# Attention block: the riding feed-forward's up products on half the rows each, two at once, with the query products of two heads moved behind a head's scores

## The chip, the cores and the metric

The program runs on one core of one Trainium2 chip. The metric is the device time of one execution in microseconds (us). The engines are TensorE (PE for its products, PEld for its weight loads), VectorE (DVE), ScalarE (ACT), GpSimd (POOL) and SyncE (SP). Each takes its instructions in the order in which the program gives them, and they wait for one another through semaphores.

## What is computed

Token ids of 64 sequences of 200 tokens are looked up in a table of 64 features, layer-normed, and taken through two layers of a Fourier filter and a feed-forward net. Then come a sigmoid attention of 8 heads and a mixture of 8 experts, each added to its input. What matters here is the second layer's feed-forward net and the attention:

```python
h = jax.nn.gelu(jnp.einsum('bsh,hf->bsf', x, d1_w[l]) + d1_b[l], approximate=False)
h = jnp.einsum('bsf,fh->bsh', h, d2_w[l]) + d2_b[l]
x = _ln(h + x, iln_w[l], iln_b[l])
...
qkt = jnp.einsum('bifh,bjfh->bijh', q, k)
attn = jax.nn.sigmoid(qkt * SCALE)
wv = jnp.einsum('bijh,bjfh->bifh', attn, v)
out = jax.nn.relu(wv.reshape(b * s, f * h) @ Wo)
```

The feed-forward net goes from 64 features up to 256 (`d1_w`, the up product), through a gelu, and down to 64 again (`d2_w`).

## The kernel before

The sequences lie in SBUF as tiles of 100 tokens with 64 features. Eight tiles make a group (16 groups), and four tiles, that is two sequences, make a pair (32 pairs). A block of the program handles the attention of all pairs. One pass of its loop, `main(g)` at L1222 for TensorE, L1085 for ScalarE and L951 for VectorE, handles the two pairs of a group: b = 0 and b = 1, eight heads h each. The first two passes and the last two are written out, and the twelve between are a hardware loop.

For each pair of heads `query` (L1140) makes the queries of two heads in the PSUM bank PTT (64 partitions each). ScalarE copies each head's half to f16 (`query_high`, L1045), and VectorE stores what the rounding left (`query_low`, L892 to L898). The next `query` waits until VectorE is done with both heads (semaphore a_tlow), since there is one bank PTT. `scores` (L1180) multiplies them with the tokens, 16 products a head, into one of two banks PS, `tanh` (L1065) on ScalarE reads these, and `mix` (L1200) multiplies the result with the values into PO. `relu` (L1072) closes a pair on ScalarE; `transpose_out` (L1209) and `constant` (L1193) turn its result. `transpose_in` (L1123), `high` (L1038), `low` (L883) and `values` (L1132) prepare the next pair.

Beside the attention rides the second layer's feed-forward net of the group that stands two further on (`AHEAD`), for the first 14 passes. Its steps have numbers k, eight for b = 0 and eight for b = 1, and `along` (L854) puts step k of pass g behind the attention's work of that head on each engine. TensorE (L1148) transposes the normed tokens at k = 8 into the bank PF, makes one of four up products at each of k = 9, 10, 11 and 12, the down products at k = 14 and the transposes back at k = 16. ScalarE (L1050) scales the transposed tokens at k = 8 (x_XT) and takes the gelu of one up product at each of k = 9 to 12. There is one bank PF, so each up product waits for the gelu of the one before.

An up product covers 4 x 100 tokens of one parity (even or odd tiles) and 128 of the 256 features. x_XT holds the 64 features of the even tiles in partitions 0 to 63 and those of the odd tiles in 64 to 127. D1Z holds the weights for parity 0 in the upper 64 rows and zeros in the lower, and the other way round for parity 1, so that a product over all 128 rows takes one parity only. `halves` (L1112) splits a product into two, by columns of the weights:

```python
for lo in range(0, m, HID):
    hi = min(lo + HID, m)
    last = nc.tensor.matmul(out[lo:hi], w[:, lo:hi], x, **flags)
```

In the profile a product over f32 operands stands as two matmul records, so one up product, with its two halves, stands as four. A record's shape 128*64 means weights of 128 rows and 64 columns. The order on TensorE in the section that the change touches, b = 1, is:

```
h=0: query(heads 2,3)  scores(0)  values  k=8  scores(1)  mix(last pair's 6,7)  k=9
h=2: query(heads 4,5)  scores(2)  transpose_out  constant  k=10  scores(3)  mix(0,1)  k=11
h=4: query(heads 6,7)  scores(4)  transpose_in  k=12  scores(5)  mix(2,3)  values
h=6: query(next pair's 0,1)  scores(6)  values  k=14  scores(7)  mix(4,5)  values
```

On ScalarE a head has query_high, tanh, then square (h = 1) or high (h = 4), then the feed-forward's step, then relu (h = 1). On VectorE head h = 4 has query_low(6), h = 5 has low and then query_low(7).

Of the kernel before, what the change touches and what calls it, by code (L numbers as in the profile page):

```python
# [9 lines left out]
ACT = mybir.ActivationFunctionType  # L10
# [4 lines left out]
HID = 64  # L15
DFF = 256
HEADS = 8
# [3 lines left out]
P = 128  # L21
# [4 lines left out]
NC = GT // 2 * S  # L26
# [56 lines left out]
def build(nc, x, emb, pos, ln0_w, ln0_b, cw, fln_w, fln_b, d1_w, d1_b, d2_w, d2_b, iln_w, iln_b,  # L83
# [5 lines left out]
    def sem(name):  # L89
        if name not in names:  # L90
            names[name] = ctx.enter_context(nc.semaphore(name))
        return names[name]
# [7 lines left out]
    with ctx:  # L100
# [6 lines left out]
        D1Z = sb(ctx, "D1Z", [P, LAYERS, 2, DFF])  # L107
# [695 lines left out]
        with ExitStack() as st:  # L803
# [27 lines left out]
            def exists(p):  # L831
                return not isinstance(p, int) or 0 <= p < PAIRS
# [17 lines left out]
            def fed(g):  # L850

                return not isinstance(g, int) or 0 <= g < GROUPS - AHEAD

            def along(step, g, k):  # L854

                if fed(g):
                    step(g, k)
                if fed(g - 1):
                    step(g - 1, 2 * HEADS + k)
# [170 lines left out]
            @block.scalar  # L1030
            def _(act):
                expert_square, expert_high = expert_norm_scalar(act, (PF, PTT))

                def square(p, b):
                    act.wait_ge(sem("a_cen"), p + 1)
                    nc.scalar.activation(SQ[b][:], CEN[b][:], ACT.Square, scale=HID ** -0.5).then_inc(sem("a_sq"), 1)

                def high(p, b):  # L1038
                    act.wait_ge(sem("a_xt"), p + 1)
                    for bb in range(2):  # L1040
                        cols = slice(bb * SEQ, (bb + 1) * SEQ)
                        nc.scalar.activation(H2[b][:, cols], PT[:, cols], ACT.Identity,
                                             accum_out=XS[b][:, bb:bb + 1]).then_inc(sem("a_h2"), 1)

                def query_high(pair, h):  # L1045
                    own = slice((h % 2) * HID, (h % 2 + 1) * HID)
                    act.wait_ge(sem("a_t"), pair + 1)
                    nc.scalar.copy(TS[h // 2 % 2][own, h % 2, :], PTT[own, 0:NC]).then_inc(sem("a_tcast"), 1)  # L1048

                def feed_forward(g, k):  # L1050
                    if k in (3, 18):
                        i = k // 18
                        act.wait_ge(sem(f"x_cen{i}"), g + 1)
                        nc.scalar.activation(fSQ[:, i], fCEN[:, i], ACT.Square, scale=HID ** -0.5).then_inc(sem(f"x_sq{i}"), 1)
                    if k == 8:
                        act.wait_ge(sem("x_xt"), g + 1)
                        nc.scalar.activation(fXT[:], PF[:, 0:NC], ACT.Identity, bias=FB[:, L1:L1 + 1],
                                             scale=FW[:, L1:L1 + 1]).then_inc(sem("x_xt_sb"), 1)
                    if 9 <= k <= 12:
                        i = k - 9  # L1060
                        act.wait_ge(sem("x_h"), 4 * g + i + 1)
                        nc.scalar.activation(fG[:, i, :], PF[:, 0:NC], ACT.Gelu,
                                             bias=D1B[:, L1, i % 2:i % 2 + 1]).then_inc(sem("x_g"), 1)

                def tanh(n, k):  # L1065
                    act.wait_ge(sem("a_s"), n + 1)
                    if not isinstance(n, int) or n >= 4:
                        act.wait_ge(sem("a_av"), n - 3)
                    nc.scalar.activation(AT[k][:], PS[k % 2][0:S, :, 0:NC], ACT.Tanh,  # L1069
                                         scale=SC[0:S, 0:1]).then_inc(sem("a_tanh"), 1)  # L1070

                def relu(p, b):  # L1072
                    act.wait_ge(sem("a_av"), (p + 1) * HEADS)
                    if late(p):
                        act.wait_ge(sem("a_ot"), p - 1)
                    act.wait_ge(sem("a_cb"), p + 1)
                    nc.scalar.activation(RO[b][:], PO[:, 0:SEQ], ACT.Relu, bias=CB[b][:], scale=SC[:, 1:2]).then_inc(sem("a_relu"), 1)

                def begin():
                    square(0, 0)  # L1080
                    high(0, 0)
                    query_high(0, 0)
                    query_high(0, 1)

                def main(g):  # L1085
                    for b in range(2):
                        p = 2 * g + b
                        nxt, nb = p + 1, 1 - b
                        for h in range(HEADS):
                            n = p * HEADS + h  # L1090
                            if h < HEADS - 2 or exists(nxt):
                                query_high(p * (HEADS // 2) + h // 2 + 1, (h + 2) % HEADS)
                            tanh(n, h % 4)
                            if exists(nxt):
                                if h == 1:
                                    square(nxt, nb)
                                if h == 4:
                                    high(nxt, nb)
                            along(feed_forward, g, b * HEADS + h)
                            if h == 1 and exists(p - 1):  # L1100
                                relu(p - 1, nb)
                            if last_pair(p) and h == 2:
                                expert_square(0, 0)
                grouped(act, begin, main)
                relu(PAIRS - 1, (PAIRS - 1) % 2)
                expert_high(0, 0)

            @block.tensor
            def _(pe):
                expert_transpose = expert_norm_tensor(pe, (PF, PTT))  # L1110

                def halves(out, w, x, m, **flags):  # L1112
# [4 lines that stand above are left out]
                    return last  # L1117
# [30 lines left out]
                def feed_forward(g, k):  # L1148

                    if k == 8:  # L1150
                        pe.wait_ge(sem("x_norm0"), g + 1)
                        if not first(g):
                            pe.wait_ge(sem("x_cen1"), g)
                        for p in range(GT // 2):
                            last = turn_halves(PF[:, p * S:(p + 1) * S],
                                               fXN[:, 2 * p:2 * p + 2, :].rearrange("s t h -> s (t h)"), P, EYE[0:S, 0:S])
                        last.then_inc(sem("x_xt"), 1)
                    if 9 <= k <= 12:
                        i = k - 9
                        if i == 0:  # L1160
                            pe.wait_ge(sem("x_xt_sb"), g + 1)
                        else:
                            pe.wait_ge(sem("x_g"), 4 * g + i)
                        halves(PF[:, 0:NC], D1Z[:, L1, i // 2, i % 2 * P:(i % 2 + 1) * P], fXT[:], P,
                               start=True, stop=True).then_inc(sem("x_h"), 1)
                    if k == 14:
                        pe.wait_ge(sem("x_g"), 4 * g + 4)
                        for c in range(2):
                            for par in range(2):
                                last = nc.tensor.matmul(PF[par * HID:(par + 1) * HID, 0:NC], D2[:, L1, c, :],  # L1170
                                                        fG[:, 2 * par + c, :], start=(c == 0), stop=(c == 1))
                        last.then_inc(sem("x_y"), 1)
                    if k == 16:
                        pe.wait_ge(sem("x_r"), g + 1)
                        for p in range(GT // 2):
                            last = turn_halves(PFR[:, 2 * p:2 * p + 2, :].rearrange("s t h -> s (t h)"),
                                               fR[:, p * S:(p + 1) * S], S, EYE[:])
                        last.then_inc(sem("x_rt"), 1)
# [43 lines left out]
                def main(g):  # L1222
                    for b in range(2):
                        p = 2 * g + b
                        nxt, nb = p + 1, 1 - b
                        for h in range(0, HEADS, 2):
                            n, k = p * HEADS + h, b * HEADS + h
                            pair = p * (HEADS // 2) + h // 2 + 1
                            if h < HEADS - 2:
                                query(pair, b, h + 2)  # L1230
                            elif exists(nxt):
                                query(pair, nb, 0)
                            scores(n, b, h)
                            if h == 0 and not first(p):
                                values(p, b, PT_ - 1)
                            if h == 2:
# [386 lines left out]
```

## Time and profile before

| | |
|---|---|
| median of 3 runs | 1434.92 us (1434.32 to 1435.38) |
| the profiled execution's own time | 1435.94 us |
| its span, first to last instruction | 1434.0 us |
| busy in the span: PE, PEld | 1222.7 us (85%), 817.9 us (57%) |
| busy in the span: DVE, ACT, POOL | 974.3, 889.9, 565.7 us |
| attention block with the riding feed-forward | about 398 to 930 us |
| experts | about 930 us to the end |

Starts are in us from the span's start. In a timeline row the first number is the start, the second the length to the end of the last of the merged instructions; a product's own length includes the time that its results need to come out, so products that follow one another overlap, and the distance from start to start is what one costs. The clock column is the share of full speed that TensorE was granted.

### The profile page before, as it was taken

To read this page: it belongs to the slowest core of one execution; us is meant where nothing else is said; L and a number is where in the kernel's file an instruction comes from. 1 tells how busy PE (TensorE), PEld (TensorE's weight loads), DVE (VectorE), ACT (ScalarE), POOL (GpSimd) and SP (SyncE) were. 2 spreads that over 40 slices of the span, in tenths; PEclk is the share of its full clock that TensorE was granted. 3 is DMA by queue.
4 is the path that set the end of the run, shared out by engine and by line. 5 is a ranking of instruction groups with operands and counts; after the bars stand their busy time and mean duration, and the time that the engine had idled before them with its cause. 6 is when DMAs were issued, how large, how long until landed. Compare 5 with 4: busy or idle time off the path is not lost. (4 is left out here: it accounts for less than half of the span.)

```text
span 1434.0 us, 34484 instructions
## 1 busy us (share of the span) xinstructions
PE 1222.7 (85%) x12943; PEld 817.9 (57%) x12943; DVE 974.3 (68%) x1805; ACT 889.9 (62%) x1532; POOL 565.7 (39%) x612
## 2 busy tenths in 40 slices
PE   0051779976599999999999999998999999999998
PEld 0041754464377777777777777884444444444443
DVE  2348659844566666677777776665778777778784
ACT  2010027612377777777777777785778777778775
POOL 6777018921111222222222222103555555655653
PEclk9999989988699999999999999998999999999999
DMA  4620220020000000000000000000000000000000
GB/s 56 126 64 21 68 77 1 0 86 23 1 2 2 2 0 0 0 0 0 0 0 0 0 0 0 1 2 1 7 7 9 10 6 6 11 6 6 11 6 12
DMA packets 52793, 22.60 MB, mean 16 GB/s; under 512 B 35070, under 2 KB 50852, under 8 KB 52708
## 3 DMA queue, kind: packets, MB, share of 16 engines
q1 hardware_dynamic: 49535, 18.53, 5.7%
q0 software_dynamic: 3200, 3.28, 1.2%
q8 instruction: 39, 0.64, 0.2%
q14 instruction: 19, 0.15, 0.0%
HBM read 18.37 MB, written 3.43 MB: 15 GB/s over the span
## 5 line engine op out<-in xcount | busy, mean ns | idle before, releaser
L1483 ACT ACTIVATE m_G<-m_PH,B1S,SC 128x400 f32<-128x400 f32 x512 | 309.2, 689 | 70.2 <-PE m_PH L1526 70.2
L1069 ACT ACTIVATE a_AT<-a_PS,SC 100x800 f32<-100x800 f32 x256 | 237.2, 927 | 49.5 <-PE a_PS L1116 45.1
L897 DVE TENSOR_TENSOR a_TS<-a_PTT,a_TS 64x400 f16<-64x400 f32 x256 | 146.4, 572 | 86.9 <-ACT a_TS L1048 82.9
L1116 PE MATMUL a_PS<-a_TS,a_H 128*64 128x200 f16 (+1 forms) x2048 | 200.1, 250 | 0.0
L1116 PE MATMUL a_PS<-a_TS,a_L 128*64 128x200 f16 (+1 forms) x2048 | 200.0, 250 | 0.0
L1204 PE MATMUL a_PO<-a_AT,a_U 100*64 100x200 f32 x2048 | 196.3, 333 | 0.0
L1541 PE MATMUL m_PY<-m_G,W2S 128*64 128x400 f32 x1024 | 194.7, 502 | 0.0
L1445 POOL TENSOR_TENSOR m_ACC<-m_ACC,m_YW 128x400 f32<-128x400 f32 x112 | 116.8, 1042 | 141.5 <-DVE m_YW L1384 141.5
L1525 PE MATMUL m_PH<-m_H,W1S 128*128 128x400 f16 x512 | 172.6, 337 | 0.0
L1526 PE MATMUL m_PH<-m_L,W1S 128*128 128x400 f16 x512 | 171.8, 336 | 0.0
L1048 ACT CAST a_TS<-a_PTT 64x400 f16<-64x400 f32 x256 | 123.8, 484 | 65.2 <-PE a_PTT L1116 62.1
L996 POOL TENSOR_TENSOR a_RS<-a_SS,EPS_L 100x4 f32<-100x4 f32 x32 | 6.4, 202 | 383.1 <-DVE a_SS L873 383.1
L1204 PEld LDWEIGHTS a_PO<-a_AT,a_U 100*64 100x64 f32 x2048 | 146.5, 137 | 14.2
L1116 PEld LDWEIGHTS a_PS<-a_TS,a_L 128*64 128x64 f16 (+1 forms) x2048 | 123.4, 105 | 17.4 <-issue 8.9
L889 DVE COPY a_U<-a_PU 100x512 f32<-100x512 f32 x128 | 88.3, 690 | 65.1 <-PE a_PU L1116 63.8
L1116 PEld LDWEIGHTS a_PS<-a_TS,a_H 128*64 128x64 f16 (+1 forms) x2048 | 122.9, 104 | 16.0 <-issue 7.7
L288 POOL DMA_INDIRECT Z<-in_L_tok_item_emb_dram,IDX x100 | 108.0, 1080 | 33.7 <-issue 30.2
L1384 DVE SCALAR_TENSOR_TENSOR m_YW<-m_PY,B2S,m_WBS 128x400 f32<-128x400 f32 x128 | 81.1, 634 | 54.1 <-PE m_PY L1541 48.4
L1541 PEld LDWEIGHTS m_PY<-m_G,W2S 128*64 128x64 f32 x1024 | 72.2, 138 | 54.1 <-issue 50.5
L1379 DVE COPY m_WBS<-m_PW 128x400 f32<-128x400 f32 x128 | 73.1, 571 | 30.3 <-PE m_PW L1535 25.4
L1525 PEld LDWEIGHTS m_PH<-m_H,W1S 128*128 128x128 f16 x512 | 50.5, 99 | 70.2 <-ACT m_G L1483 42.4
L630 ACT ACTIVATE f_SQ<-f_CEN 100x512 f32<-100x512 f32 x36 | 21.2, 622 | 86.1 <-DVE f_CEN L569 86.1
(229 smaller groups left out, 2313.4 us busy)
## 6 DMA issues: line engine op xcount, KB each, us to landing
T<-kernels_dram SPq DMA_DIRECT2D x32, 312.5 KB
out_dram<-m_OUT SPq DMA_DIRECT2D x16, 200.0 KB
Z<-in_L_tok_item_emb_dram,IDX POOLq DMA_INDIRECT x100, 3.2
W1N<-in_L_ffn_W_dram SPq DMA_DIRECT2D x2, 512.0 KB
POS<-in_L_tok_pos_emb_dram SPq DMA_DIRECT2D x2, 350.0 KB
W1R<-in_L_ffn_W_dram SPq DMA_DIRECT2D x1, 512.0 KB
W2S<-in_L_ffn_W_dram SPq DMA_DIRECT2D x1, 512.0 KB
D1Z<-in_L_tok_d_w_dram SPq DMA_DIRECT2D x2, 128.0 KB
```

Source lines behind the costliest of these rows:

```text
L288: nc.gpsimd.indirect_dma_start(Z[:, t, :], None, emb, bass.IndirectOffsetOnAxis(ap=IDX[:, t:t + 1], axis=0)).then_inc(sem(f"gathered{t // ...
L889: nc.vector.tensor_copy(U[b][:, i, :, :].rearrange("s h d -> s (h d)"), PU[0:S, :]).then_inc(sem("a_u_sb"), 1)
L897: nc.vector.tensor_tensor(ts[other, h % 2, :], PTT[own, 0:NC], ts[own, h % 2, :], ALU.subtract).then_inc(sem("a_tlow"), 1)
L1048: nc.scalar.copy(TS[h // 2 % 2][own, h % 2, :], PTT[own, 0:NC]).then_inc(sem("a_tcast"), 1)
L1069: nc.scalar.activation(AT[k][:], PS[k % 2][0:S, :, 0:NC], ACT.Tanh, scale=SC[0:S, 0:1]).then_inc(sem("a_tanh"), 1)
L1116: last = nc.tensor.matmul(out[lo:hi], w[:, lo:hi], x, **flags)
L1204: last = nc.tensor.matmul(PO[bb * HID:(bb + 1) * HID, 0:SEQ], U[b][:, 2 * bb + jc, h, :], AT[h % 4][:, bb, jc * SEQ:(jc + 1) * SEQ], start ...
L1445: nc.gpsimd.tensor_tensor(ACC[b][:], ACC[b][:], YW[e % 2][:], ALU.add).then_inc(sem("m_acc"), 1)
L1483: nc.scalar.activation(G[e % 2][:, k, c, :], PH[i][:, 0:NC], ACT.Gelu, bias=B1S[:, e, c:c + 1], scale=SC[:, 2:3]).then_inc(sem("m_gelu"), 1)
L1525: nc.tensor.matmul(PH[i][:, 0:NC], w, EH2[b][:, k, :], start=True, stop=False)
L1526: nc.tensor.matmul(PH[i][:, 0:NC], w, EL2[b][:, k, :], start=False, stop=True).then_inc(sem("m_h"), 1)
L1541: last = nc.tensor.matmul(PY[k * HID:(k + 1) * HID, 0:NC], W2S[:, e, c, :], G[e % 2][:, k, c, :], start=(c == 0), stop=(c == 1))
```

## The change

ScalarE, TensorE and a helper are edited; VectorE, GpSimd and the loads are not. The four up products of a group are made at two steps, k = 9 and k = 11, two at each: the parity-0 product over rows 0 to 63 into PTT, the queries' bank, and the parity-1 product over rows 64 to 127 into PF, both with 128 columns. Each step waits for the low parts of the last queries, since it writes their bank. ScalarE takes both gelus behind one another, PTT's first. In b = 1 the query products at h = 2 and h = 4 stand behind the scores of their head and wait for the gelu that frees PTT; ScalarE's tanh of that head stands before the query's cast.

```diff
+            def postponed(g, b, h):
+                return fed(g) and b == 1 and h in (2, 4)
...
-                    if 9 <= k <= 12:
-                        i = k - 9
-                        act.wait_ge(sem("x_h"), 4 * g + i + 1)
-                        nc.scalar.activation(fG[:, i, :], PF[:, 0:NC], ACT.Gelu,
-                                             bias=D1B[:, L1, i % 2:i % 2 + 1]).then_inc(sem("x_g"), 1)
+                    if k in (9, 11):
+                        c = (k - 9) // 2
+                        act.wait_ge(sem("x_h"), 2 * g + c + 1)
+                        for par, bank in enumerate((PTT, PF)):
+                            nc.scalar.activation(fG[:, 2 * par + c, :], bank[:, 0:NC], ACT.Gelu,
+                                                 bias=D1B[:, L1, c:c + 1]).then_inc(sem("x_g"), 1)
...
+                            if postponed(g, b, h):
+                                tanh(n, h % 4)
                             if h < HEADS - 2 or exists(nxt):
                                 query_high(p * (HEADS // 2) + h // 2 + 1, (h + 2) % HEADS)
-                            tanh(n, h % 4)
+                            if not postponed(g, b, h):
+                                tanh(n, h % 4)
...
-                    if 9 <= k <= 12:
-                        i = k - 9
-                        if i == 0:
+                    if k in (9, 11):
+                        c = (k - 9) // 2
+                        if c == 0:
                             pe.wait_ge(sem("x_xt_sb"), g + 1)
                         else:
-                            pe.wait_ge(sem("x_g"), 4 * g + i)
-                        halves(PF[:, 0:NC], D1Z[:, L1, i // 2, i % 2 * P:(i % 2 + 1) * P], fXT[:], P,
-                               start=True, stop=True).then_inc(sem("x_h"), 1)
+                            pe.wait_ge(sem("x_g"), 4 * g + 2)
+                        pe.wait_ge(sem("a_tlow"), 2 * ((2 * g + 1) * (HEADS // 2) + c + 2))
+                        for par, bank in enumerate((PTT, PF)):
+                            own = slice(par * HID, (par + 1) * HID)
+                            last = nc.tensor.matmul(bank[:, 0:NC], D1Z[own, L1, par, c * P:(c + 1) * P], fXT[own],
+                                                    start=True, stop=True)
+                        last.then_inc(sem("x_h"), 1)
...
+                            if postponed(g, b, h):
+                                scores(n, b, h)
+                                pe.wait_ge(sem("x_g"), 4 * g + h - 1)
                             if h < HEADS - 2:
                                 query(pair, b, h + 2)
                             elif exists(nxt):
                                 query(pair, nb, 0)
-                            scores(n, b, h)
+                            if not postponed(g, b, h):
+                                scores(n, b, h)
```

## Rows read from the trace of the kernel before

**Rows 1.** Windows: busy time by stage; PEclk is the granted clock, in shares.
```profile
core 0: us, PE busy (x) PEld busy (x) DVE busy (x) ACT busy (x) POOL busy (x), PEclk, DMA share, GB/s
398.00:930.00 532.00, 516.20 (x7800) 414.85 (x7802) 370.41 (x652) 402.22 (x711) 116.24 (x136) 1.00 0.00 0
```

**Rows 2.** Instructions on the tile x_PF: duration in ns, min/median/max, first and last start.
```profile
L1116 PE MATMUL x_PF<-x_XT,D1Z x224: 496/500/530, 400.7 to 906.4; 128*64 128x400 f32 x112
...
L1057 ACT ACTIVATE x_XT<-x_PF,FB,FW x14: 684/684/686, 398.9 to 896.6; 128x400 f32<-128x400 f32 x14
```

**Rows 3.** Waits of PEld, 396 to 920 us: total, times, longest.
```profile
PEld x_PF L1116 <- DVE x_XN L925: 17.3, 14, 1.3
...
PEld a_PTT L1116 <- DVE a_TS L897: 8.5, 13, 0.7
...
PEld a_PU L1116 <- ACT a_RO L1077: 4.3, 14, 0.3
```

**Rows 4.** Timeline of PE, the section of one pass: start, length, last start of xN included.
```profile
592.24 0.84 PE L1116 MATMUL x_PF<-x_XT,D1Z 128*64 128x400 f32 x4
592.92 0.34 PE L1116 MATMUL a_PTT<-a_H,AS 128*64 128x400 f16 x2
...
594.19 0.65 PE L1116 MATMUL a_PU<-EYE,a_RO 128*64 128x128 f32 x8
...
594.75 0.88 PE L1116 MATMUL x_PF<-x_XT,D1Z 128*64 128x400 f32 x4
595.45 0.27 PE L1116 MATMUL a_PS<-a_TS,a_H 128*36 128x200 f16 x2
...
596.14 1.53 PE L1204 MATMUL a_PO<-a_AT,a_U 100*64 100x200 f32 x16
597.49 0.85 PE L1116 MATMUL x_PF<-x_XT,D1Z 128*64 128x400 f32 x4
...
603.03 0.35 PE L1116 MATMUL a_PTT<-a_H,AS 128*64 128x400 f16 x2
```

**Rows 5.** Timeline of ACT in the same section.
```profile
593.13 0.59 ACT L1062 ACTIVATE x_G<-x_PF,D1B 128x400 f32<-128x400 f32 x1 [0.26 <-PE x_PF L1116]
593.62 0.51 ACT L1077 ACTIVATE a_RO<-a_PO,a_CB,SC 128x200 f32<-128x200 f32 x1
594.03 0.47 ACT L1048 CAST a_TS<-a_PTT 64x400 f16<-64x400 f32 x1
594.40 0.93 ACT L1069 ACTIVATE a_AT<-a_PS,SC 100x800 f32<-100x800 f32 x1
...
599.42 0.93 ACT L1069 ACTIVATE a_AT<-a_PS,SC 100x800 f32<-100x800 f32 x1
600.24 0.33 ACT L1042 ACTIVATE a_H<-a_PU 128x200 f16<-128x200 f32 x1
```

**Rows 6.** Timeline of DVE in the same section.
```profile
591.64 0.58 DVE L897 TENSOR_TENSOR a_TS<-a_PTT,a_TS 64x400 f16<-64x400 f32 x1 [0.25 <-ACT a_TS L1048]
...
601.01 0.58 DVE L885 TENSOR_TENSOR a_L<-a_PU,a_H 128x400 f16<-128x400 f32 x1 [1.05 <-ACT a_H L1042]
602.01 0.58 DVE L897 TENSOR_TENSOR a_TS<-a_PTT,a_TS 64x400 f16<-64x400 f32 x1 [0.42 <-ACT a_TS L1048]
```

**Rows 7.** Timeline of PE in the experts: between weights of 64 and 128 columns.
```profile
1200.24 1.51 PE L1541 MATMUL m_PY<-m_G,W2S 128*64 128x400 f32 x8
1201.68 0.34 PE L1525 MATMUL m_PH<-m_H,W1S 128*128 128x400 f16 x1
...
1202.88 0.33 PE L1526 MATMUL m_PH<-m_L,W1S 128*128 128x400 f16 x1
1203.14 0.36 PE L1535 MATMUL m_PW<-m_WT,SEL 128*64 128x400 f16 x2
```

**Rows 8.** Timeline of PE: eight f32 products after an idle stretch.
```profile
284.21 1.56 PE L696 MATMUL f_PY<-f_G,D 128*64 128x400 f32 x8 [0.34 <-ACT f_G L645]
```

**Rows 9.** Line L343, products on rows 0 to 63 only, at half the clock.
```profile
L343 PEld LDWEIGHTS BP_<-WO,WXT x16: 330/330/331, 81.6 to 84.8; 64*128 64x128 f32 x16
```

## The prediction

> **What bounds the kernel now.** I read the windows by stage first, then TensorE's waits, then the timelines of one pass. From 398 to 930 us, the block that the change edits, PE is busy 516 of 532 us at the full granted clock, ACT 402 and DVE 370 [rows 1]. The passes repeat closely: the first and the last x_XT of 14 start 398.9 and 896.6 us [rows 2], so a pass takes 497.7 / 13 = 38.3 us. PE's largest waits are few: for the normed tokens 17.3 us over 14 passes, for the low part of the queries 8.5, for relu 4.3 [rows 3]. So TensorE's order bounds this block, and a change pays if it shortens the stretch of the pass that it edits, unless another engine's chain becomes the longer one. That stretch runs from the first up product at 592.24 to the next pair's query at 603.03: 10.79 us [rows 4]. Behind it the order is unchanged and everything waits relative to TensorE, so I expect the shift reached at that query to last to the end of the pass, 14 times.
>
> **TensorE's part.** An up product costs 592.92 - 592.24 = 0.68 us [rows 4]: four records, two halves side by side in two passes of 0.34. Before there are four a group, 2.72 us. After there are two steps; if the two products of a step run side by side on their rows as the halves do on their columns, each costs 0.68, together 1.36. That removes 1.36 us a pass, 19.0 us in all, before what is added.
>
> **Added: a change of the array's division, four times a pass.** All work around has weights of 64 or fewer columns over all rows; the new products have 128 columns over 64 rows. Rows 7 show a change between 64 and 128 columns. The last m_PY pass starts at 1200.24 + 1.51 - 0.50 = 1201.25, and m_PH at 1201.68: 0.43 instead of 0.34, so 0.09 to 0.10 more. The other way, 1202.88 to 1203.14 is 0.26 instead of 0.17: 0.09, and the next record is 0.02 to 0.03 longer [rows 7]. The Trainium skill ("TensorEngine Tiling (Array Packing)", Tiling Modes, Key Properties) says that a change of tiling mode drains the engine. By that rule, the trace agrees: some 0.1 us at each change, and it speaks against this edit, which makes four a pass where there was none.
>
> After such a change the first weights can't be loaded under the stream before. Eight products after an idle stretch take 1.56 us [rows 8] where m_PY's eight take 1.51 [rows 7], so 64 columns cost 0.05 exposed; 128 columns I take at twice that, 0.10. A set of 128 f32 columns over 64 rows takes 3.2 / 15 = 0.21 us at half the clock [rows 9], which fits 0.10 at the full clock. So the way in costs 0.10 + 0.10 = **0.20** and the way out 0.09 + 0.02 = **0.11**. Bounds for the way in: 0.10 (weights hidden) and 0.31 (both products' sets one after another). No row shows this division itself, nor products on two row halves at once.
>
> **Step k = 9.** It waits for x_XT, long ready, and for the low part of head 3, which ends 591.64 + 0.58 = 592.22 [rows 6], with 0.06 of signalling (relu ends 593.62 + 0.51 = 594.13 [rows 5], its transposes start 594.19 [rows 4]) 592.28. The drain ends only at 592.34, so this wait costs nothing now; scores(2) queue behind it. The products stream from 592.44, the second pass from 592.78, and with a record's 0.50 [rows 2] they end at 593.28.
>
> ScalarE then takes two gelus where one stood, each 593.62 - 593.13 = 0.49 from start to start, and relu follows for 0.51 [rows 5]: relu ends 593.28 + 0.98 + 0.51 = 594.77, and transpose_out starts 594.83 instead of 594.19. Meanwhile TensorE has done scores(2) (0.69) and the postponed query: PTT's gelu ends 593.28 + 0.59 = 593.87, before which scores(2) ends too (592.44 + 0.68 + 0.11 + 0.69 = 593.92). The query's new wait costs at most 0.05, in front of a longer gap for relu. That gap is **what is late next**. transpose_out and constant take 594.75 - 594.19 = 0.56, so scores(3) starts 595.39, against 595.45 before [rows 4]. Up to here, with half of the up work done, 0.06 is won.
>
> **Step k = 11.** scores(3) takes 0.69 and mix 597.49 - 596.14 = 1.35 [rows 4]: 597.43. Its new wait, for the low part of head 5, holds nothing: tanh(2) starts 594.77 - 0.10 = 594.67, cast 4 at +0.82, cast 5 at +0.49, its low part some 0.5 and 0.58 later, near 597.1. The step streams from 597.63 and ends 597.43 + 0.20 + 0.34 + 0.50 = 598.47. Two chains lead from there to the query at 603.03:
> - ScalarE and VectorE: gelu, gelu 0.98; tanh(4) 600.24 - 599.42 = 0.82; cast 6 594.40 - 594.03 = 0.37; high until low starts, 601.01 - 600.24 = 0.77; low 0.58 + 0.02; low part of head 7 0.58; signal 0.06 [rows 5, 6]. Sum 4.18: **602.65**. Tanh(4) was before the last gelu and is now behind two.
> - TensorE: from 597.49 to 603.03 it needed 5.54 with two up products in it [rows 4]; 5.54 - 1.36 = 4.18, plus 0.20 + 0.68 + 0.11: 597.43 + 5.17 = 602.60. The postponed query(6) waits for a gelu that ends 598.47 + 0.59 + 0.06 = 599.12, and TensorE is there at 597.43 + 0.99 + 0.69 = 599.11.
>
> The query starts at 602.65, **0.38 us earlier**. ScalarE's casts, tanh and relus stay the same in number and only swap places; GpSimd, the DMA queues and SP have nothing in this section. Waits on x_h fall from four to two, waits on a_tlow and x_g rise by two each; their instructions run ahead under the products, and if they did not, the 0.06 of a signal each would be the price, within the range. Sum: 14 x 0.38 = **5.3 us**. The profiled execution took 1435.94 us, of which 1434.0 is span, 1.0 above the median of 1434.92. Against its own time this is 1430.6; against the median **1429.6**.
>
> **Bounds.** The way in counts twice. At 0.10 the pass wins 0.58, 8.1 us: 1426.8. At 0.31 it wins 0.16, 2.2 us: 1432.7.
>
> **Rivals.**
> 1. *Slower: the two products of a step run one behind the other.* Place: inside the steps k = 9 and 11. For it: no row shows row halves together. Against it: column halves do (four records in 0.84 us [rows 4]), and the banks differ. Price 2 x 0.68 on both chains: 0.38 - 1.36 = -0.98 a pass, 13.7 us slower, 1448.6. It decides from 0.19 of added time a step on.
> 2. *Slower: they overlap by one pass only.* Each product has two passes; if the second product's first pass must start behind the first one's second, a step has three pass times of 0.34. Price 0.68 a pass, net -0.30: 4.2 us slower, 1439.1. The Trainium skill ("TensorE: Matmul & The Clock Gate", Part 3, what overlaps and what doesn't) says that products start and end strictly in order. By that rule, the column halves too would take three pass times, and they take two (0.68), so the trace speaks against it here.
> 3. *No change: the weights of each pass stay exposed* (0.21 for the second pass's two sets as well). That is 0.42 a pass, net -0.04: 1435.5.
> 4. *The whole gain*: changes of division cost nothing and no chain of ScalarE binds: 19.0 us, 1416.0. Against it stand rows 7 and the relu gap.
> 5. The change can't fail to do what it says in number; that the half-row products fall back to the whole array is rival 1.
>
> **How the numbers follow.** Forecast 0.57, rival 1 0.10, rival 2 0.09, rival 3 0.15, rival 4 0.05, other small losses 0.04. Some 0.2% (2.9 us) is what a measurement can tell from no change. Of the forecast's share, the part with a way in above 0.29 falls within it (0.11). Faster: 0.46 + 0.05 = 0.51. Same: 0.11 + 0.13 = 0.24. Slower: 0.10 + 0.09 + the rest = 0.25. The range 1425 to 1440 takes in the bounds and rivals 2 and 3 and leaves out rivals 1 and 4 and a few hundredths.
>
> **What would show it.** The passes would take 37.9 us. A step's four records would start as two pairs 0.34 apart, with 0.10 to 0.20 idle ahead of them; four records at four different starts speak for rivals 1 or 2. The wait of transpose_out for relu would grow from 0.3 to near 0.5 us a pass. The query of the next pair would show a short wait for the low part of head 7. If the passes shorten by 1 us or more, my price of the changes of division is wrong; if PE waits long for tanh or the casts, my chain on ScalarE is.

## The result, and the profile after

The changed kernel took 1431.83 us in the median of 8 runs (1430.38 to 1433.37), against 1435.56 us for the kernel before (8 runs, 1434.32 to 1437.55). The ratio is 0.9974 with a 95% interval of 0.9963 to 0.9984: faster by 0.26%, or 3.7 us. The forecast was 5.3 us, which made 1429.6 us from the median of 1434.92 (3 runs) that was known then. The profiled execution has a span of 1430.1 us against 1434.0.

The instructions on the tile x_XT show the length of a pass, and that the products now have 64 rows and 128 columns:

```profile
L1175 PE MATMUL a_PTT<-x_XT,D1Z x56: 495/537/601, 400.6 to 900.3; 64*128 64x400 f32 x56
...
L1175 PE MATMUL x_PF<-x_XT,D1Z x56: 496/548/601, 400.6 to 900.3; 64*128 64x400 f32 x56
L1061 ACT ACTIVATE x_XT<-x_PF,FB,FW x14: 683/685/686, 398.6 to 892.6; 128x400 f32<-128x400 f32 x14
```

A pass takes (892.6 - 398.6) / 13 = 38.00 us, against 38.28 [rows 2]. That is 0.28 us a pass, and 14 x 0.28 = 3.9 us, so the whole difference lies in the passes of this loop. The half of a record's durations that is longer than 0.50 us is the first pass of each product, which waits for its weights.

The timeline of PE in the section that rows 4 showed, now 1.64 us earlier in the execution (mix starts at 589.25 and streams 1.35 us, to 590.60; before, the same point was 592.24):

```profile
589.25 1.53 PE L1216 MATMUL a_PO<-a_AT,a_U 100*64 100x200 f32 x16
590.71 0.60 PE L1175 MATMUL a_PTT<-x_XT,D1Z 64*128 64x400 f32 x1
590.71 0.60 PE L1175 MATMUL x_PF<-x_XT,D1Z 64*128 64x400 f32 x1
591.15 0.50 PE L1175 MATMUL a_PTT<-x_XT,D1Z 64*128 64x400 f32 x1
591.15 0.50 PE L1175 MATMUL x_PF<-x_XT,D1Z 64*128 64x400 f32 x1
591.58 0.27 PE L1124 MATMUL a_PS<-a_TS,a_H 128*64 128x200 f16 x2
...
592.34 0.36 PE L1124 MATMUL a_PTT<-a_H,AS 128*64 128x400 f16 x2
592.54 0.34 PE L1124 MATMUL a_PTT<-a_L,AS 128*64 128x400 f16 x2
593.24 0.65 PE L1124 MATMUL a_PU<-EYE,a_RO 128*64 128x128 f32 x8 [0.36 <-ACT a_RO L1082]
...
593.79 0.27 PE L1124 MATMUL a_PS<-a_TS,a_H 128*36 128x200 f16 x2
...
594.48 1.54 PE L1216 MATMUL a_PO<-a_AT,a_U 100*64 100x200 f32 x16
595.95 0.60 PE L1175 MATMUL a_PTT<-x_XT,D1Z 64*128 64x400 f32 x1
...
596.39 0.50 PE L1175 MATMUL a_PTT<-x_XT,D1Z 64*128 64x400 f32 x1
...
600.90 0.38 PE L1124 MATMUL a_PU<-BS,a_L 128*64 128x512 f16 x2
601.12 0.35 PE L1124 MATMUL a_PTT<-a_H,AS 128*64 128x400 f16 x2
```

Three things can be read here. The two products of a step start together, in two passes 0.44 us apart, so the row halves do run side by side. Ahead of the first pass TensorE is idle for 0.11 us, the first pass is 0.10 longer than 0.34, and behind the second the scores start 0.09 later than they could. And transpose_out starts 0.53 us behind the end of the query ahead of it (592.54 + 0.17 = 592.71), where the gap was 0.25 before: there the scores start at 593.25 and stream for 0.69 us, to 593.94, and the transposes start 594.19 [rows 4].

```profile
593.25 0.26 PE L1116 MATMUL a_PS<-a_TS,a_H 128*64 128x200 f16 x2
```

The section from 590.60 to 601.12 takes 10.52 us against 10.79: 0.27 won.

PEld's waits of 396 to 920 us put that gap in one line, to be held against rows 3:

```profile
PEld x_PF L1124 <- DVE x_XN L929: 17.3, 14, 1.3
PEld a_PTT L1124 <- DVE a_TS L901: 13.1, 28, 0.7
PEld a_PU L1124 <- ACT a_RO L1082: 10.5, 14, 0.8
```

The wait for relu grew from 4.3 to 10.5 us, the one for the normed tokens stayed at 17.3. ACT in the same section shows why:

```profile
590.82 0.41 ACT L1040 ACTIVATE a_SQ<-a_CEN 100x256 f32<-100x256 f32 x1
591.70 0.59 ACT L1067 ACTIVATE x_G<-a_PTT,D1B 128x400 f32<-128x400 f32 x1 [0.47 <-PE x_PF L1175]
592.19 0.59 ACT L1067 ACTIVATE x_G<-x_PF,D1B 128x400 f32<-128x400 f32 x1
592.66 0.52 ACT L1082 ACTIVATE a_RO<-a_PO,a_CB,SC 128x200 f32<-128x200 f32 x1
593.07 0.94 ACT L1074 ACTIVATE a_AT<-a_PS,SC 100x800 f32<-100x800 f32 x1
```

ScalarE is idle for 0.47 us, takes two gelus, and only then relu, whose inputs have been there since mix ended. That idle time ahead of the gelus is what the first experiment uses.

### The profile page after: what moved, and what is told of

It is laid out like the page before. It is cut to its first block and busy times, and to the rows that moved or that the text cites. A ratio compares the mean times of both kernels' runs of the same rounds, so it can differ in the third digit from the quotient of the medians.

```text
span 1430.1 us, 34244 instructions
## 1 busy us (share of the span) xinstructions
PE 1214.2 (85%) x12831; PEld 800.2 (56%) x12831; DVE 974.2 (68%) x1805; ACT 886.6 (62%) x1532; POOL 565.0 (40%) x612
## 5 line engine op out<-in xcount | busy, mean ns | idle before, releaser
L1124 PE MATMUL a_PS<-a_TS,a_H 128*36 128x200 f16 (+1 forms) x2048 | 200.2, 251 | 0.0
L1124 PE MATMUL a_PS<-a_TS,a_L 128*36 128x200 f16 (+1 forms) x2048 | 199.5, 250 | 0.0
L1124 PEld LDWEIGHTS a_PS<-a_TS,a_H 128*36 128x36 f16 (+1 forms) x2048 | 119.7, 104 | 25.8 <-issue 18.6
L1124 PEld LDWEIGHTS a_PS<-a_TS,a_L 128*36 128x36 f16 (+1 forms) x2048 | 121.1, 105 | 10.7 <-issue 3.3
```

## The experiments

My theory after the result: half-row products in pairs remove 1.36 us a pass; four changes of the array's division and the later relu give most of it back. Eight kernels were run. Each was timed beside the kernel before. The length of a pass comes from the first and the last x_XT of its profile, as above.

**1. relu_first.** In the changed kernel, on ScalarE:

```diff
-                            along(feed_forward, g, b * HEADS + h)
                             if h == 1 and exists(p - 1):
                                 relu(p - 1, nb)
+                            along(feed_forward, g, b * HEADS + h)
```

> The changed kernel with relu moved ahead of the two gelus of step k = 9 on ScalarE, all else as changed. My theory: the two gelus in front of relu hold transpose_out for 0.53 us a pass (query(4) ends 592.71, the transposes start 593.24), and ScalarE has 0.47 us free ahead of the gelus, into which relu's 0.41 fits. Expected: the gap ahead of transpose_out goes, each pass 0.5 us shorter (38.0 to 37.5), 7 us in all, near 1424.5 us. Rival: relu ahead delays the gelus and with them the later chain by what it saves, then nothing changes, 1431.8.

Measured: 1422.58 us (4 runs, 1421.33 to 1424.07), 0.9909 of the kernel before (0.9894 to 0.9924). This is 9.3 us below the changed kernel's median; the profiles' spans are 8.0 apart and the passes 0.57: a pass takes (886.2 - 399.6) / 13 = 37.43 us. The timeline of PE:

```profile
590.39 0.36 PE L1124 MATMUL a_PTT<-a_H,AS 128*64 128x400 f16 x2
590.59 0.34 PE L1124 MATMUL a_PTT<-a_L,AS 128*64 128x400 f16 x2
590.75 0.60 PE L1124 MATMUL a_PU<-EYE,a_RO 128*64 128x128 f32 x8
```

and of ACT:

```profile
589.18 0.51 ACT L1082 ACTIVATE a_RO<-a_PO,a_CB,SC 128x200 f32<-128x200 f32 x1
589.75 0.59 ACT L1067 ACTIVATE x_G<-a_PTT,D1B 128x400 f32<-128x400 f32 x1
```

The transposes follow the query at once, and the gelu starts 589.75 - (589.20 + 0.50) = 0.05 us behind its products, as it did when relu stood behind it. Part of the 0.57 us is a gap that the kernel before had too, as the next experiment shows; the rest was a price of the change, and it could be avoided. This kernel beats both.

**2. before_relu_first.** The same move in the kernel before, to see how much of this gain has nothing to do with the change.

> The kernel before with the same one move: relu ahead of the first gelu. My theory: transpose_out waits 0.24 us a pass there, which goes: 14 x 0.24 = 3.4 us faster than before, near 1432. Rival: relu's place is worth the same 7 us in both kernels, or nothing in the kernel before because the gelus then come later.

Measured: 1431.77 us (10 runs), 0.9971 (0.9962 to 0.9980); passes of 37.98 us, 0.30 shorter than before, of which 0.24 was expected. So the move alone is worth about as much as the whole change. Together they give 38.28 - 37.43 = 0.85 us a pass, alone 0.28 and 0.30: with relu out of the way the change is worth 0.55 a pass. And 0.57 - 0.30 = 0.27 us is what the change's own delay of relu cost, which agrees with the gap that grew by 0.53 - 0.25 = 0.28.

**3. whole_array.** The changed kernel's order and waits, with all 128 rows:

```diff
-                            own = slice(par * HID, (par + 1) * HID)
-                            last = nc.tensor.matmul(bank[:, 0:NC], D1Z[own, L1, par, c * P:(c + 1) * P], fXT[own],
-                                                    start=True, stop=True)
+                            last = halves(bank[:, 0:NC], D1Z[:, L1, par, c * P:(c + 1) * P], fXT[:], P,
+                                          start=True, stop=True)
```

> The changed kernel with its order, banks and waits, but the up products over all 128 rows in two column halves as before: no change of the array's division. My theory: each step streams 1.36 us from the end of mix at once, its last record ends 0.47 us later than with half rows, twice a pass: 0.94 us, 13 us slower than the changed kernel, near 1445, slower than before by 9. Rival: the order alone brought the gain and the half rows nothing, then the time stays near 1432.

Measured: 1446.19 us (4 runs), 1.0079 (1.0063 to 1.0094); passes of 39.05 us, 1.05 more than in the changed kernel. The order and the two banks alone lose 0.77 us a pass against the kernel before. The half rows are what pays for them. Of the 0.11 beyond the expected 0.94, 0.09 lies in step k = 9:

```profile
592.91 1.53 PE L1215 MATMUL a_PO<-a_AT,a_U 100*64 100x200 f32 x16
594.30 0.89 PE L1124 MATMUL a_PTT<-x_XT,D1Z 128*64 128x400 f32 x4
595.03 0.84 PE L1124 MATMUL x_PF<-x_XT,D1Z 128*64 128x400 f32 x4
```

The step starts 0.04 us behind the end of mix (592.91 + 1.35 = 594.26), and its first product takes 0.73 instead of 0.68. The expected part arrives by a wait that the changed kernel's list for 396 to 900 us doesn't have:

```profile
PEld a_PTT L1124 <- ACT x_G L1067: 6.1, 26, 0.2
```

The scores now end before PTT's gelu does, and the postponed query waits up to 0.2 us for it.

**4. query_ahead.** The changed kernel with the queries at their old place:

```diff
                             if postponed(g, b, h):
-                                scores(n, b, h)
                                 pe.wait_ge(sem("x_g"), 4 * g + h - 1)
...
-                            if not postponed(g, b, h):
-                                scores(n, b, h)
+                            scores(n, b, h)
```

and on ScalarE tanh behind the cast for every head.

> The changed kernel with the two queries back ahead of their scores on TensorE and the tanh behind the cast on ScalarE; they still wait for PTT's gelu. My theory: TensorE then idles 0.76 us ahead of query(4), of which the relu wait takes back most (0.16 is left), and 0.7 ahead of query(6), so 0.85 us a pass, 12 us slower than the changed kernel, near 1443.5. Rival: ScalarE's chain bounds the section anyway and the place of the queries costs nothing, 1432.

Measured: 1442.72 us (4 runs), 1.0057 (1.0041 to 1.0072); passes of 38.78 us, 0.78 more than in the changed kernel. The wait is where it was expected:

```profile
PEld a_PTT L1121 <- ACT x_G L1067: 34.7, 26, 1.3
```

That is 1.3 us each, twice a pass, counted from the weight load before. TensorE's own idle time, from the end of the last product's results, is 0.69 us at each of the two places (0.76 and 0.7 expected); this is the first:

```profile
594.92 0.36 PE L1121 MATMUL a_PTT<-a_H,AS 128*64 128x400 f16 x2 [0.69 <-ACT x_G L1067]
```

Sharing the queries' bank is only worth it with scores to put under the gelu.

**5 and 6. extra_half_rows, extra_all_rows.** One tiny product more, at a place in the other half of the pass, once with the new division and once with the old:

```diff
+                    if k == 5 and not first(g):
+                        pe.wait_ge(sem("x_cen1"), g)
+                        nc.tensor.matmul(PF[:, 0:8], D1Z[0:HID, L1, 0, 0:P], fXT[0:HID, 0:8], start=True, stop=True)
```

The control has `PF[0:HID, 0:8], D1Z[:, L1, 0, 0:HID], fXT[:, 0:8]`.

> The changed kernel with one more tiny product (8 columns of tokens, 64 rows by 128 columns) at step k = 5 of b = 0, on 13 passes; its result is overwritten before use. TensorE is packed there. My theory: the way in and the way out of the other division are what it costs: 0.10 drain, 0.10 exposed weights, 0.10 out, and two short records, 0.36 us a pass, 4.7 us in all, near 1436.5. Rival: a change of division costs nothing by itself (the gaps at the steps are the waits for the low part and for x_XT), then it costs what the product over all rows costs, 0.05 to 0.1 a pass, 1 us.

> Its control: the same tiny product at the same place over 128 rows with 64 columns, so with no change of division. Both theories: 0.05 to 0.1 us a pass, 1 us, near 1432.5 to 1433.

Measured: 1436.37 us (11 runs), 1.0007 (0.9998 to 1.0016), with half rows, and 1432.59 us (11 runs), 0.9979 (0.9970 to 0.9988), over all rows. The two lines of the product, the one with half rows first:

```profile
L1180 PE MATMUL x_PF<-x_XT,D1Z x26: 252/263/273, 428.2 to 889.3; 64*128 64x8 f32 x26
```
```profile
L1180 PE MATMUL x_PF<-x_XT,D1Z x26: 174/189/203, 427.5 to 884.5; 128*64 128x8 f32 x26
```

They differ by 3.8 us over 13 products, 0.29 each; the passes of the two profiles, 38.44 and 38.09, by 0.35. The forecast's way in and way out were 0.20 + 0.11 = 0.31. This is the price of one pair of changes of division, weights included, though with eight columns there is hardly a stream to hide the second pass's weights under, so it need not divide as in a step. The timeline of the run with half rows shows the idle time by itself:

```profile
465.10 1.53 PE L1219 MATMUL a_PO<-a_AT,a_U 100*64 100x200 f32 x16
466.56 0.38 PE L1180 MATMUL x_PF<-x_XT,D1Z 64*128 64x8 f32 x2
```

Mix streams until 465.10 + 1.35 = 466.45, and the product starts 0.11 us later, at a place without a wait for low parts. The Trainium skill ("TensorEngine Tiling (Array Packing)", Tiling Modes, Key Properties) says that a change of mode drains the engine, while a change of tile within a mode does not. By that, the trace agrees: 0.3 us with the change, and under 0.1 for the same small product in the mode of the products around it.

**7. same_rows.** Both products of a step on rows 0 to 63:

```diff
-                            own = slice(par * HID, (par + 1) * HID)
-                            last = nc.tensor.matmul(bank[:, 0:NC], D1Z[own, L1, par, c * P:(c + 1) * P], fXT[own],
+                            own = slice(0, HID)
+                            last = nc.tensor.matmul(bank[:, 0:NC], D1Z[own, L1, 0, c * P:(c + 1) * P], fXT[own],
```

> The changed kernel with both products of a step on rows 0 to 63 (the odd tiles get the even tiles' up products, so their result is wrong). My theory: on the same rows they go one behind the other, each step 0.68 us longer: 1.36 a pass, 19 us slower than the changed kernel, near 1451; this is the price that rival 1 of the prediction had. Rival: what makes them run together is the two banks and not the rows, then the time stays near 1432.

Measured: 1449.17 us (4 runs), 1.0095 (1.0079 to 1.0110); passes of 39.32 us, 1.32 more than in the changed kernel. The timeline of PE:

```profile
596.53 0.94 PE L1175 MATMUL a_PTT<-x_XT,D1Z 64*128 64x400 f32 x2
597.30 0.83 PE L1175 MATMUL x_PF<-x_XT,D1Z 64*128 64x400 f32 x2
598.07 0.27 PE L1124 MATMUL a_PS<-a_TS,a_H 128*64 128x200 f16 x2
```

One product behind the other, 1.54 us for the step instead of 591.58 - 590.71 = 0.87. With two banks and one row half nothing overlaps: what lets the two run together is the rows. That both row halves can't share one bank was not tried.

**8. late_gelu.** relu_first, with the last gelu moved to k = 13:

```diff
+                            if (c, par) != (1, 1):
+                                nc.scalar.activation(fG[:, 2 * par + c, :], bank[:, 0:NC], ACT.Gelu,
...
+                    if k == 13:
+                        nc.scalar.activation(fG[:, 3, :], PF[:, 0:NC], ACT.Gelu,
+                                             bias=D1B[:, L1, 1:2]).then_inc(sem("x_g"), 1)
```

> Relu ahead of the gelus (as in relu_first), and the last gelu moved from k = 11 to k = 13, behind tanh(5), so that tanh(4), cast 6 and the tokens' high part come earlier on ScalarE. My theory: in relu_first the next pair's query starts as soon as TensorE has done the values, so TensorE's own order binds and this wins nothing: passes of 37.4 us, 1422.6. Rival: the chain over ScalarE and VectorE still binds the query, then some 0.2 to 0.4 us a pass come back, 3 to 5 us, near 1419.

Measured: 1423.56 us (4 runs), 0.9914 (0.9898 to 0.9929); passes of (887.1 - 400.7) / 13 = 37.42 us, against 37.43. Nothing moved, though the edit did shorten the other chain. The weights of the next pair's query, which wait for the low part of head 7, are loaded 0.17 us ahead of their product:

```profile
599.46 0.11 PEld L1128 LDWEIGHTS a_PTT<-a_H,AS 128*64 128x64 f16 x2
```
```profile
599.63 0.36 PE L1128 MATMUL a_PTT<-a_H,AS 128*64 128x400 f16 x2
```

In relu_first they are loaded 0.01 us ahead (598.57 and 598.58). So TensorE's own order binds the section there, and a shorter chain on ScalarE is worth nothing more.

## Why the prediction was right, and where it was off

The direction, the mechanism and the range held; the size was 5.3 us forecast and 3.7 measured. Step by step, with the forecast's times shifted by 1.64 us to the new execution:

- **The pair of products.** Forecast: side by side, in two passes. Measured: all four records in two starts. Rivals 1 and 2 are out, and same_rows shows rival 1's price to be right (1.32 against 1.36 a pass). No row of before had shown two row halves together; the column halves were the right row to take it from, and the third pass time that rival 2 priced did not come. The timeline sorts records by their start, so it does not show in which order the four were issued.
- **The way in and out.** Forecast 0.20 and 0.11 (range 0.10 to 0.31 for the way in). Measured in place: 0.11 + 0.10 and 0.09 to 0.11; by extra_half_rows 0.29 to 0.35 for both. The prices from the experts' rows and from the exposed load held. Rows 9, which only backed the 0.10, were read as taken at half the clock; the profile's clock column shows 1.00 from 81 to 85 us, and only the durations point to a slower clock there (0.33 us for a load of this form, 0.18 in the changed kernel's passes). Rival 3 would have needed the second pass's loads exposed too; they are not: from the second start to the scores it is 0.43, which is 0.34 and the way out.
- **The new wait for the low parts.** Forecast at nothing, because the drain ends later. The profile names it ahead of the first products of some passes, but head 3's low part ends at 590.01 + 0.58 = 590.59, and the products start at 590.71. At k = 11 the low parts end 0.26 us before mix does (595.57 and 594.48 + 1.35 = 595.83), and the idle time is as long, 595.95 - 595.83 = 0.12:

```profile
590.01 0.58 DVE L901 TENSOR_TENSOR a_TS<-a_PTT,a_TS 64x400 f16<-64x400 f32 x1 [0.25 <-ACT a_TS L1052]
...
594.39 1.18 DVE L901 TENSOR_TENSOR a_TS<-a_PTT,a_TS 64x400 f16<-64x400 f32 x2 [2.71 <-ACT a_TS L1052]
```

No run took the wait away. In whole_array, where no change of division hides it, the step starts 0.04 behind mix.

- **What is late next: relu.** Forecast 593.19 for the transposes, measured 593.24, and scores(3) at 593.75 against 593.79. Moving relu gives 0.57 us a pass, of which 0.30 was there to be had before and 0.27 is the cost of the change's delay.
- **The term that was mis-sized**, as read from the distances in the timelines, is the end of each product to the start of its gelu. The step wrote that the products end at 593.28 and started ScalarE at once; the signal of 0.06 that the same text charged from relu to its transposes, and from the low part to the query, was left out here. Measured, it is 591.70 - (591.15 + 0.50) = 0.05 at k = 9 and 596.94 - 596.89 = 0.05 at k = 11. Both lie on the chain. The query then started at 601.12 and not at 601.01, so a pass won 0.27 to 0.28 and not 0.38. 14 x 0.10 = 1.4 us is the difference between 5.3 and the 3.9 that the passes show; no run tests this term by itself. Rows 4 and 5 had it: the first products end 592.24 + 0.84 = 593.08 and the gelu starts 593.13.
- **The two chains.** Forecast as nearly equal, 602.65 and 602.60. In the changed kernel the values end at 600.90 + 0.22 = 601.12, when the query starts, and the low part of head 7 ends at 600.47 + 0.57 = 601.04 and releases the query's weights at 601.10:

```profile
600.47 0.57 DVE L901 TENSOR_TENSOR a_TS<-a_PTT,a_TS 64x400 f16<-64x400 f32 x1
```
```profile
601.10 0.11 PEld L1124 LDWEIGHTS a_PTT<-a_H,AS 128*64 128x64 f16 x2 [0.30 <-DVE a_TS L901]
```

So both bind within 0.02 us, and late_gelu confirms for relu_first that shortening ScalarE's chain alone gives nothing.

Of the other signs, the passes took 38.00 us where 37.9 was written. The two starts of a step are 0.44 apart and not 0.34, since the exposed weights lengthen the first pass instead of standing as idle time. The wait for relu grew to 10.5 / 14 = 0.75 us a pass, by the list of waits, where near 0.5 was written.

The book of a pass, read from TensorE's timeline: the two steps take 0.98 and 0.99 us up to the next scores, where four products took 4 x 0.68 = 2.72, so 0.75 of the 1.36 is left behind the changes of division. The later relu takes 0.28 of it. Some 0.13 goes into the idle time ahead of the two postponed queries (the scores' stream ends near 592.27, the query starts 592.34), and most of the rest into the longer first records behind these and behind the steps (592.54 - 592.34 = 0.20 instead of 0.17). That leaves the 0.27 to 0.28.

## What to carry to other kernels

Packing products by rows into an order that is packed by columns pays only for what is left after two changes of division per visit, here 0.3 us a pair against 0.68 saved. From that price it follows, though no run here tried it, that the visits should be few and long. When operations on a second engine are bunched, look at what stood between them and is now late: here relu, whose inputs were ready, stood behind two gelus, and moving it into the idle time ahead of them was worth more than the change. And charge every hand-over between engines, in both directions; two forgotten signals of 0.05 us account for nearly the whole error in size.

## What the runs showed that was not expected

One line moved on ScalarE, relu ahead of the gelus, took 9.3 us from the changed kernel and 3.8 to 4.1 us from the kernel before (1431.77 against 1435.56 and 1435.86), though ScalarE is busy only 62% of the span. On the same rows (same_rows) the second product costs no more than its two passes: the products start at 596.53 and 597.30 and the scores at 598.07, 0.77 us each, but the first 0.77 holds the exposed weights at the way in and the second the way out, 0.10 and 0.09. So the second product's weights were hidden under the first one's stream, on the same rows too.
